# Products of zeros on TensorE in the waits of an audio tower kernel

### What is the reference?

```python
def reference(x, ...):
    h = tok(x)               # 5-frame window, 320 -> 128, relu, batch norm: h is (8, 371, 128)
    h = h + ssm(layernorm(h))        # layer norm, w_in, conv of 4 taps, silu, B/C/dt, scan, gate, w_out
    h = h + moe0(layernorm(h))       # top 2 of 8 experts for each sequence, 128 -> 512 -> 128, gelu
    h = h + attention(layernorm(h))  # q, k, v, softmax(QK/8), one row masked, times v
    h = h + moe1(layernorm(h))       # each of 8 experts takes its top 92 tokens of each sequence
    return h

def scan_step(h, dt_t, B_t, C_t, u_t):          # 256 channels x 16 states, 371 steps
    h = exp(dt_t[..., None] * A) * h + dt_t[..., None] * B_t[:, None, :] * u_t[..., None]
    return h, einsum('bds,bs->bd', h, C_t)
```

### What does the change do?

A tile `zeros` (128x128) is cleared first on VectorE. `fill` issues products of it by itself, 128 columns wide, into a bank that holds nothing needed; they are complete sums of their own. `fill_open` issues the same products as further terms of the sum that is open in the y bank, and does nothing where none is open. 9 products stand ahead of the input layer, 12 behind the first relu, 16 in the front of sequence 0, 8 in that of sequence 1, and 20 behind the scores of sequence 6. In each turn there are 3 behind the gate product, 4 behind the dt products, 2 behind each of the first two transposes of the probabilities, and 6 behind the router's.

```diff
--- before.py
+++ after.py
@@ -79,6 +79,7 @@
         mean_mat = sb("mean_mat", [P, P])
         center_mat = sb("center_mat", [P, P])
         ident = sb("ident", [P, P])
+        zeros = sb("zeros", [P, P])
         ones_row = sb("ones_row", [1, P])
         pick_gate_raw = sb("pick_gate_raw", [P, E])
         pick_gate = sb("pick_gate", [P, E])
@@ -255,6 +256,7 @@
         tok_mm, tok_relu, bn_part, tok_step, tok_act = (
             sem(n) for n in ("tok_mm", "tok_relu", "bn_part", "tok_step", "tok_act"))
         a_exp, a_ready, weights_made = sem("a_exp"), sem("a_ready"), sem("weights_made")
+        zeros_ready = sem("zeros_ready")
 
 
         F_MEAN, F_VAR, F_XI, F_Z, F_BC, F_DT, NF = 0, 1, 2, 4, 6, 7, 9
@@ -994,6 +996,7 @@
         @block.vector
         def _(dve):
 
+            dve.memset(zeros[:, :], 0.0).then_inc(zeros_ready, 1)
             dve.memset(x2[64:P, :, T_IN - 1:T_IN], 0.0).then_inc(x_padded, 1)
             dve.memset(ssm_in[:, 0:CONV - 1], 0.0)
             dve.memset(eps_col[:, 0:1], EPS)
@@ -1303,8 +1306,24 @@
         @block.tensor
         def _(pe):
             mm = nc.tensor.matmul
+
+            def fill(times, bank):
+
+                for _ in range(times):
+                    mm(bank[:, 0:P], zeros[:, :], zeros[:, :], start=True, stop=True)
+
+            y_open = [False]
+
+            def fill_open(times):
+
+                if y_open[0]:
+                    for _ in range(times):
+                        mm(y_bank[:, 0:P], zeros[:, :], zeros[:, :], start=False, stop=False)
+
             for s in (read_summed, down_mm, f_read, *a_read, p_read):
                 grant(pe, s)
+            pe.wait_ge(zeros_ready, 1)
+            fill(9, psum[:, 0, :])
             pe.wait_ge(tokw_loaded, 16)
             pe.wait_ge(x_padded, 1)
 
@@ -1315,6 +1334,8 @@
                 mm(y, tok_w_sb[:, 0, :], x2[:, b, 0:T], start=True, stop=False)
                 mm(y, tok_w_sb[:, 1, :], x2[:, b, 2:2 + T], start=False, stop=False)
                 mm(y, tok_w_sb[:, 2, :], x2[:, b, 4:4 + T], start=False, stop=True).then_inc(tok_mm, 1)
+            pe.wait_ge(tok_relu, 1)
+            fill(12, psum[:, 0, :])
             pe.wait_ge(tok_relu, B)
             pe.wait_ge(ident_step, 4)
             pe.wait_ge(pick_step, 4)
@@ -1332,10 +1353,14 @@
                 if b >= 3:
                     wait(pe, a_read[1], b - 2, 0)
                 mm(f, center_mat[:, :], cols(tok_y, b), start=True, stop=True).then_inc(f_mm.sem, 1)
+                if b < 2:
+                    fill((2, 8)[b], p_bank)
                 yield FRONT_AT["var"]
                 wait(pe, f_squared, b, 1)
                 wait(pe, f_read, b, F_VAR)
                 mm(f, mean_mat[:, :], f_square, start=True, stop=True).then_inc(f_mm.sem, 1)
+                if b == 0:
+                    fill(6, p_bank)
 
                 def conv(half, place):
                     for j in range(CONV):
@@ -1366,11 +1391,17 @@
                 for half in range(HALVES):
                     ins = mm(f, w_bc[:, half, :], xc[i][:, half, :], start=(half == 0), stop=(half == 1))
                 ins.then_inc(f_mm.sem, 1)
+                if b == 0:
+                    fill(2, p_bank)
                 for half in range(HALVES):
                     yield FRONT_AT[f"dt{half}"]
                     wait(pe, f_read, b, F_DT if b == 0 else F_DT + half)
                     mm(dt_bank(b, half)[:, 0:T], w_dt_sb[:, P * half:P * (half + 1)], bc_f32, start=True, stop=True)\
                         .then_inc(f_mm.sem, 1)
+                if b == 0:
+                    fill(6, p_bank)
+                else:
+                    fill_open(4)
 
             def add_group(b, i, g):
 
@@ -1381,9 +1412,12 @@
                     if half == 0 and b + 1 < B:
                         wait(pe, f_read, b + 1, F_Z + 2)
                     mm(y_bank[:, 0:T], diag_d[:, half, :], xc[i][:, half, :], start=True, stop=False)
+                    y_open[0] = True
                 wait(pe, pairs_added, b, 2 * g + 2)
                 mm(y_bank[:, 0:T], ident[:, :], read_of(b, g)[:, 0, :], start=False, stop=last)\
                     .then_inc(read_summed.sem, 1)
+                if last:
+                    y_open[0] = False
 
             def slot(n, i, at, after, scan, behind, ahead):
                 if after:
@@ -1419,6 +1453,8 @@
                 yield places["gate"]
                 place = tile(A_GATE)
                 mm(place[0:1, 0:E], pooled[:, :], gate_w_sb[:, :], start=True, stop=True).then_inc(a_mm.sem, 1)
+                if b < B - 1:
+                    fill_open(3)
                 yield places["wcol"]
                 wait(pe, gate_step, b, 5)
                 place = tile(A_WCOL)
@@ -1487,6 +1523,8 @@
                                ones_row[0:1, 0:1], start=True, stop=True)
                     mm(place[:, 0:T], q_t[:, P * s:P * (s + 1)], k_t[:, :], start=True, stop=True)\
                         .then_inc(p_mm.sem, 1)
+                    if b == B - 2:
+                        fill((5, 5, 10)[s], psum[:, 0, :])
                 for s, (t0, n) in enumerate(TILES):
                     yield places["turn"][s]
                     if s == 0:
@@ -1496,6 +1534,8 @@
                         ins = mm(place[0:n, P * q:P * (q + 1)], probs[:, q, t0:t0 + n], diag[:, q, :],
                                  start=True, stop=True)
                     ins.then_inc(p_mm.sem, 1)
+                    if b < B - 2 and s < 2:
+                        fill_open(2)
                 yield places["attn"]
                 place = tile(P_ATTN)
                 for s, (t0, n) in enumerate(TILES):
@@ -1514,6 +1554,8 @@
                     ins = mm(place[:, E * s:E * (s + 1)], xn4[:, P * s:P * (s + 1)], router_sb[:, :],
                              start=True, stop=True)
                 ins.then_inc(p_mm.sem, 1)
+                if b < B - 2:
+                    fill_open(6)
                 yield places["gates"]
                 place = tile(P_GATES)
                 for s in range(3):
```

### What did one profiled run look like?

How to read it: one execution, slowest core, us unless ns; L and a number is a source line. 1 busy time by engine, 2 the same in 40 slices (tenths; PEclk the granted TensorE clock), 3 DMA queues, 4 the chain that set the end, 5 groups by cost and what they waited for, 6 DMA issues and landing times. The chain is left out here.

```text
span 763.6 us, 7587 instructions
## 1 busy us (share of the span) xinstructions
PE 602.7 (79%) x2128; PEld 387.4 (51%) x2128; DVE 566.6 (74%) x958; ACT 511.6 (67%) x967; POOL 477.5 (63%) x339
## 2 busy tenths in 40 slices
PE   7647265778878879888788896676698988979998
PEld 4324032444444545445445443333375867868897
DVE  2338988799689779778879969988362465658986
ACT  2266557767767768767777884553476778787675
POOL 1059997986877787876877787762341735543333
PEclk9778558898899699699799889798799999989999
DMA  6053622711620730550441361103100000000000
GB/s 154 0 215 120 225 84 79 259 40 57 242 89 4 254 130 3 189 189 9 171 177 41 101 237 53 46 11 125 56 6 13 10 1 1 17 32 1 12 12 22
DMA packets 17608, 66.58 MB, mean 87 GB/s; under 512 B 2822, under 2 KB 6430, under 8 KB 17502
## 3 DMA queue, kind: packets, MB, share of 16 engines
q1 hardware_dynamic: 17278, 65.87, 24.9%
q10 hardware_dynamic: 288, 0.23, 0.1%
HBM read 62.38 MB, written 2.18 MB: 85 GB/s over the span
## 5 line engine op out<-in xcount | busy, mean ns | idle before, releaser
L1086 DVE TENSOR_TENSOR_SCAN psum<-psum,scan_area 128x371 f32<-128x371 f32 x256 | 223.9, 919 | 47.9 <-ACT psum L845 27.4
L705 POOL TENSOR_TENSOR scan_area<-carried,b_area 128x1484 f32<-128x1484 f32 x63 | 193.2, 3073 | 32.7 <-DVE psum L1086 32.7
L845 ACT ACTIVATE psum<-carried,neg_a 128x371 f32<-128x371 f32 x256 | 135.1, 563 | 58.8 <-DVE scan_area L1068 58.7
L714 POOL TENSOR_TENSOR scan_area<-scan_area 128x742 f32<-128x742 f32 x64 | 96.0, 1500 | 66.5 <-DVE scan_area L1068 66.5
L1068 DVE TENSOR_TENSOR scan_area<-psum,c_area 128x742 f32<-128x742 f32 x128 | 118.5, 926 | 3.5 <-issue 0.5
L1248 DVE TENSOR_TENSOR hid_g<-hid,psum 128x742 f32<-128x742 f32 x64 | 59.3, 926 | 50.8 <-ACT hid L959 27.8
L1527 PE MATMUL psum<-x_parts,weights_hi 128*128 128x372 f32 x256 | 85.1, 368 | 6.6 <-ACT gates_hl L947 4.3
L959 ACT ACTIVATE hid<-psum,vecs 128x371 f32<-128x371 f32 x128 | 66.0, 568 | 29.1 <-PE psum L1527 28.6
L1385 PE MATMUL psum<-scan_area,ident 128*128 128x371 f32 x128 | 59.0, 559 | 16.5 <-POOL scan_area L716 16.5
L716 POOL TENSOR_TENSOR scan_area<-scan_area 128x371 f32<-128x371 f32 x64 | 62.2, 971 | 5.0
L1435 PE MATMUL psum<-xn,expert 128*128 128x371 f32 x128 | 54.4, 547 | 8.8 <-ACT hid L887 4.4
(11 more groups left out here) (222 smaller groups left out, 1195.0 us busy)
## 6 DMA issues: line engine op xcount, KB each, us to landing
b_area<-b_dram SPq DMA_DIRECT2D x32, 742.0 KB, 6.1
c_area<-c_dram SPq DMA_DIRECT2D x32, 742.0 KB, 4.2
expert<-moe SPq DMA_DIRECT2D x16, 514.5 KB, 4.1
weights_raw<-moe_w SPq DMA_DIRECT2D x4, 512.0 KB, 5.5
x_area<-xn SPq DMA_DIRECT2D x8, 185.5 KB, 2.1
out<-out_sb SPq DMA_DIRECT2D x8, 185.5 KB, 2.0
x_area<-x_t SPq DMA_DIRECT2D x1, 562.5 KB, 6.1
x_area<-x_t SPq DMA_DIRECT2D x1, 561.0 KB, 8.2
```

Of the source, the lines that this page charges most:

```text
L705: pool.tensor_tensor(drive[g % 2], dtu[i][:, half:half + 1, :].to_broadcast([P, GROUP, T]), b_rows[:, GROUP * states:GROUP * (states + 1), ...
L714: pool.tensor_tensor(r[:, 0:2, :], r[:, 0:2, :], r[:, 2:4, :], ALU.add).then_inc(pairs_added.sem, 1)
L845: act.activation(ring[u % 2][:, k, 0:T], dt[i][:, half, :], ACT.Exp, scale=neg_a[:, at:at + 1])\
L1086: ins = dve.tensor_tensor_scan(h, h, drive[u // 2 % 2][:, UNIT * (u % 2) + k, :], 0.0, ALU.mult, ALU.add)
```

### What were the times without the change?

| | |
|---|---|
| time, median of 3 runs | 767.14 us (766.06 to 767.31) |
| the profiled execution | 765.41 us, span 763.6 us |
| PE busy | 602.7 us, 79% of the span, x2128 |
| DVE busy | 566.6 us, 74% |
| ACT busy | 511.6 us, 67% |
| POOL busy | 477.5 us, 63% |
| mean granted clock of TensorE | 0.868 |

### What was predicted before the run?

The prediction took the kernel to wait in the opening and parts of each turn for TensorE at its lower rate; 16 us from six turns, 5 from the opening and 2 from the end, 23 off 767, gave 744 us (730 to 759).

### Faster or slower?

Run time went down by 3.6%.

| | before | after |
|---|---|---|
| time, median of 4 runs | 767.22 us (766.06 to 767.44) | 739.63 us (736.85 to 740.64) |
| ratio | | 0.9638, 95% interval 0.9609 to 0.9667 |
| span of the profiled execution | 763.6 us | 738.5 us |
| PE busy | 602.7 us | 602.5 us, with 348 records more |
| mean granted clock of TensorE | 0.868 | 0.945 |

A forecast was written before the change was run, and what follows sets the result against it.

The forecast's parts named there:

- A full-rate turn gains 2.7 us: Each turn: most of VectorE's two waits, 2.73 and 1.49 us, goes, together about 3.5 us; less the delay, some 2.7 us.
- The products of zeros delay the turn by up to 1 us: Each turn: 17 products of zeros, about 4 us, nearly all in idle time, delay it at most 1 us.
- Six turns gain: The turns: some 2.7 us gained in each of six, 16 us in all.
- The opening gains 5 us, 1.9 of them in the input layer: Before the first scan: input layer, mean and variance, and first convolution gain 5 us, all on the path.
- The term of 1.9 us: Input layer: three products at low rate before the rate rises, 0.6 us each, 1.9 us saved.
- the 3.2 forecast: Opening behind the input layer: mean and variance save 1.2 us, the first convolution about 2 us.
- The end gains 2 us: Last scores and the products of the last layer behind them: about 2 us saved.
- The other side, 773 us if zeros do not lift the clock: Turns: 17 half-rate products push transposes and sums back about 1 us in six turns, 773 us; slower given 0.05.

### Why was the prediction right?

The forecast was 744 us between 730 and 759; the kernel took 739.63 us against 767.22 us. The main cause was the one forecast: TensorE's granted clock, 0.868 in the mean before and 0.945 after. The products of zeros keep TensorE busy in waits after which it used to run at half rate, and the attention products, for which VectorE waited, then take 2.14 us for 4.08. With the products of zeros left out of the turns alone, the kernel took 761.15 us, with turns of 61 us again; with them kept in the turns alone, it took 747.17 us. The direct evidence is one execution in which the products of zeros in the turns were 8 columns wide instead of 128 (756.63 us): its turns with the same instructions took 57.4 to 58.2 us where the clock held behind the transposes (1.00 over 13 us) and 60.9 and 61.1 us where it fell (0.53).

In the Trainium skill, the page "TensorE: Matmul & The Clock Gate" says in Part 1, The HAM clock gate, that throttled is the default and activity releases it. The trace agrees: the second transpose took 1.65 us behind short waits and 0.94 us where those were filled. Its part on HAM oscillation tells of kernels that pay the fall again at every repetition of a wait; here five turns each had it at the same place, 59.6 to 61.6 us long, and in the changed kernel, without it, they take 56.6 to 57.3 us.

The total came out 4.6 us beyond the forecast of 23 us, and its terms missed in both directions, so that it lies this close is in part luck. In the terms below a mark is the start of VectorE's add `h<-tok_y,psum`, which comes once in a turn.

- **A full-rate turn gains 2.7 us.** Right in mechanism, too small in size: 3.7 us a turn. VectorE's idle time in one turn adds up to 0.37 + 2.73 + 1.48 + 3.32 + 0.26 + 1.49 + 0.60 = 10.25 us before and 0.37 + 4.87 + 0.26 + 0.60 = 6.10 us after; 4.15 us less for a turn that is 4.33 us shorter. The sum left out the wait of 1.48 us for the last product of a half's sum, which went too. It left out as well what was given back: the wait for ScalarE's decays grew by 1.55 us, as ScalarE is then busy with four pairs of gelu and two table loads of 1.28 us each, which take as long after as before.
- **The products of zeros delay the turn by up to 1 us.** Not borne out in the five turns that gain. From VectorE's softmax scale to the first transpose it is 1.50 us after and 1.24 us before, 0.26 us more; from the same scale to the first attention product it is 6.42 us for 7.19. The rest fits into idle time. In the turn from the seventh mark to the eighth it did come, about 1 us.
- **Six turns gain.** That step failed for the last one: five did. The turn from the seventh mark to the eighth took 55.05 us for 54.83. VectorE's wait of 1.71 us for the attention products went there too, but its wait for the last product of a half's sum grew from 1.37 to 3.27 us. TensorE waits 3.9 us ahead of the router's products in both kernels and is at the low rate behind them; the six products of zeros took 2.91 us there and pushed what follows back by about 1 us, and the low rate lasted longer. In the kernel without the nine products ahead of the input layer, with the same instructions in this turn, the rate was up by the next centring product (0.86 us for 1.58), VectorE waited 0.22 us and the turn took 51.98 us. What decides which way it goes is open. 18.4 us in five turns stand against 16 us forecast for six.
- **The opening gains 5 us, 1.9 of them in the input layer.** The term of 1.9 us failed. With nine products ahead of it the layer runs at full rate from its first product, but its third sequence then waits 1.64 us for the second part of x, and the layer ends at 22.8 us for 22.7. Without the nine the kernel took 738.68 us, no longer than with them, though its one trace was 3.2 us behind at the second mark and made that good in a turn that the edit does not touch; so no worth is seen, and a small one is not excluded. The rest, mean, variance and first convolution, brought the first scan from 51.05 to 48.06 us: 3.0 us, close to the 3.2 forecast. 4.4 us were there by the first mark; in the four other kernels with all products of the opening it was 2.5 to 3.9 us.
- **The end gains 2 us.** 2.5 us lie behind the last mark in the two traces; six runs with these products took 225.6 to 227.9 us from there to the end, two without them 228.1 and 229.0 us. Three of the six, at 227.8 and 227.9 us, are within 0.4 us of the kernel before, and no run took these products away alone, so this gain is not shown.
- **The other side, 773 us if zeros do not lift the clock.** They lift it: the granted clock is 1.00 in each of the four turns from mark 2 to 6 and 0.94 in the fifth, where it was 0.85 to 0.89 before.

### What carries over to other kernels?

Read the granted clock next to the waits: a chain that waits for TensorE behind a run of short idle times may be waiting for half rate, and products without effect, sized to those idle times, buy the full rate back. Test their width: at 8 columns instead of 128 they filled almost the same time and held the clock in only part of the turns (756.63 us for 739.63). Price each place by the wait that ends behind it: what another engine or a transfer ends anyway (here the second part of x, and ScalarE's gelu) takes the gain back. Measure the places together: those around the transposes gave 14.9 us alone and those behind the router's 6.6 us, but 18.2 us together.

### What did the runs show of the hardware?

- A product's cost hardly falls with its width at this size: with 8 columns, six records took 0.83 us, with 128 columns 0.94 us at the same place of a turn; the weight loads before them took 212 and 207 ns in the mean of 218 records. For the clock the two are not alike: behind the router's products the full rate held in five of five turns with 128 columns and in none with 8.
- The fall came behind short waits only. In the kernel before, TensorE's longest idle time from 286 us to the fall at 310 us was 1.13 us.
- The clock does not answer alike to like work. Within one execution with products of 8 columns the same stretch of a turn ran at the low rate twice (attention products of 4.08 us, granted clock 0.53) and at the full rate three times (2.14 us, 1.00). In the input layer the rate rose at 9.4 us in one kernel and at about 11 us in another, from first products at 5.5 and 5.7 us. The profile's granted clock does not show that: from 5.0 to 9.4 us of the kernel before it reads 1.00, while the products took 1.4 to 1.6 us, so there their duration decides.
- Stretches with the same instructions differ from trace to trace: the first scan began at 47.9 to 49.2 us in five kernels with the same opening, and the turn from the seventh mark to the eighth took 51.98, 55.03 and 55.05 us in three kernels. The changed kernel's four runs spread over 3.8 us, those of before over 1.4 us.
